# Graph attention kernel: a row sum taken from ScalarE to VectorE, and one step of the block's tail moved

## The diff under test

The four partial sums of adj of a row (`pair_adj_sum`) were added by a ScalarE activation that accumulates into column D of `y`, with semaphore `total_ready` for the store of the row. Now VectorE adds them with a reduce in `finish_max`, and adds 1.0 into column D of `y` in step 1 of the tail; the store waits for `y_ready` alone, and the second layer's square roots take the column without a bias. Step 3 of the tail, which reads `acc` and adds into `y`, goes from place (3, 1) to place (3, 0): from behind `low_from_psum` and `mask` of step 3 to between `mark` and `low_from_psum`.

```diff
--- before.py
+++ after.py
@@ -187,6 +187,7 @@
     row_max = sb("row_max", [P, SLOTS], F32)
     exp_bias = sb("exp_bias", [P, SLOTS], F32)
     present = sb("present", [P, SLOTS], F32)
+    adj_sum = sb("adj_sum", [P, SLOTS], F32)
     exp_sum = sb("exp_sum", [P, SLOTS], F32)
     exp_inv = sb("exp_inv", [P, SLOTS], F32)
     factor = sb("factor", [P, SLOTS], F32)
@@ -250,15 +251,13 @@
     tail = sem("tail")
     slots_free = sem("slots_free")
     y_ready = sem("y_ready")
-    total_ready = sem("total_ready")
 
     X_PARTS = [(-3, 5), (-3, 7), (-2, 3), (-2, 5)]
     BY_DVE = 2
     REST = (QUARTERS - BY_DVE) * QUARTER // BLOCKS
     REST_AT = {(-2, 6): range(0, REST // 2), (-1, 0): range(REST // 2, REST)}
     TAIL_STEPS = 5
-    TOTAL_AT = 4
-    TAIL = {(1, 0): (0,), (1, 1): (1,), (2, 1): (2,), (3, 1): (3,), (4, 1): (4,), (5, 0): (5,)}
+    TAIL = {(1, 0): (0,), (1, 1): (1,), (2, 1): (2,), (3, 0): (3,), (4, 1): (4,), (5, 0): (5,)}
 
     def number(r, off):
 
@@ -349,8 +348,6 @@
 
         def put_row(r, off):
             sp.wait_ge(y_ready, number(r, off) + 1)
-            sp.sem_inc(carried, 1)
-            sp.wait_ge(total_ready, number(r, off) + 1)
             sp.sem_inc(carried, 1)
             sp.dma_start(y_rows[bass.ds(number(r, off) * P, P), :],
                          y[:, off % SLOTS, :]).then_inc(y_free[off % SLOTS], 16)
@@ -483,18 +480,8 @@
             await_place(act, r, off, k, BY_PE, PE_PLACES)
             act.activation(pe_hi[:, pe_place(off, k), :], turned[:, :], ACT.Copy).then_inc(hi_ready, 1)
 
-        def total_adj(r, off):
-
-            u, b = off % SLOTS, number(r, off)
-            act.wait_ge(x_loaded[u], 16 * uses(r, off))
-            act.wait_ge(adj_summed, PAIRS * (b + 1))
-            act.activation(pair_adj_sum[:, u, :], pair_adj_sum[:, u, :], ACT.Identity,
-                           accum_out=y[:, u, D:D + 1]).then_inc(total_ready, 1)
-
         def period(r, off, t):
             for k in range(STEPS):
-                if k == TOTAL_AT and does(t, 0):
-                    total_adj(r, off)
                 if (t, k) in X_PARTS:
                     x_high_part(X_PARTS.index((t, k)))
                 o, there, kk = ahead(off, t, k, HIGH_AHEAD)
@@ -588,6 +575,7 @@
             dve.wait_ge(masked, PAIRS * b + PAIRS)
             dve.tensor_reduce(row_max[:, u:u + 1], pair_max[:, u, :], AX_X,
                               ALU.max).then_inc(max_found, 1)
+            dve.tensor_reduce(adj_sum[:, u:u + 1], pair_adj_sum[:, u, :], AX_X, ALU.add)
             dve.wait_ge(max_found, b + 1)
             dve.tensor_scalar(present[:, u:u + 1], row_max[:, u:u + 1], MASKED / 2,
                               gains[:, 1:2], ALU.is_gt, ALU.mult)
@@ -612,11 +600,12 @@
                                   ALU.add).then_inc(tail, 1)
             elif n == 1:
                 dve.reciprocal(exp_inv[:, u:u + 1], exp_sum[:, u:u + 1]).then_inc(tail, 1)
+                dve.wait_ge(x_loaded[u], 16 * uses(r, off))
+                dve.tensor_scalar(y[:, u, D:D + 1], adj_sum[:, u:u + 1], 1.0, None, ALU.add)
             elif n == 2:
                 dve.tensor_scalar(factor[:, u:u + 1], exp_inv[:, u:u + 1],
                                   present[:, u:u + 1], None, ALU.mult).then_inc(tail, 1)
             elif n == 3:
-                dve.wait_ge(x_loaded[u], 16 * uses(r, off))
                 dve.wait_ge(multiplied, STEPS * b + STEPS)
                 dve.scalar_tensor_tensor(out=y[:, u, 0:D], in0=acc[off % 2][:, 0:D],
                                          scalar=factor[:, u:u + 1], in1=y[:, u, 0:D],
@@ -765,7 +754,6 @@
     stats = sb("stats1", [P, BLOCKS, 6], F32)
     mean_var = sb("mean_var1", [P, BLOCKS, 2], F32)
     eps = sb("eps", [P, 1], F32)
-    one = sb("one", [P, 1], F32)
     root = sb("root1", [P, BLOCKS, 1], F32)
     rstd = sb("rstd1", [P, BLOCKS, 1], F32)
 
@@ -904,8 +892,7 @@
                 act.wait_ge(inverted_in, q - Y_BUFS + 1)
             if q == 0:
                 act.wait_ge(eps_ready, 1)
-            act.activation(root_in[:, u, :, 0:1], y_in[:, u, :, D:D + 1], ACT.Sqrt,
-                           bias=one[:, 0:1])
+            act.activation(root_in[:, u, :, 0:1], y_in[:, u, :, D:D + 1], ACT.Sqrt)
             act.activation(root_in[:, u, :, 1:2], y_in[:, u, :, D + 2:D + 3], ACT.Sqrt,
                            bias=eps[:, 0:1]).then_inc(rooted_in, 1)
 
@@ -952,8 +939,7 @@
                     high_part(r, o, kk)
                 if k == ROOT_AGAIN_AT and has(t, 0):
                     act.wait_ge(x1_loaded, 16 * (n + 1))
-                    act.activation(root_again[:, :, 0:1], x1[:, :, D:D + 1], ACT.Sqrt,
-                                   bias=one[:, 0:1])
+                    act.activation(root_again[:, :, 0:1], x1[:, :, D:D + 1], ACT.Sqrt)
                     act.activation(root_again[:, :, 1:2], x1[:, :, D + 2:D + 3], ACT.Sqrt,
                                    bias=eps[:, 0:1]).then_inc(rooted_again, 1)
                 if not has(t, -1):
@@ -1071,7 +1057,6 @@
         return period
 
     def prepare(dve):
-        dve.memset(one[:, :], 1.0)
         dve.memset(eps[:, :], EPS).then_inc(eps_ready, 1)
         vector_periods(dve)(0, -1, -1)
```

## The computation

```python
def _L0_gnn_ref(inputs, adj, H_v):
    scores = jnp.squeeze(inputs @ H_v, -1)
    mask = adj != 0.0
    logits = jnp.where(mask, adj * scores[None, :], neg)
    m = jnp.max(logits, axis=1, keepdims=True)
    e = jnp.where(mask, jnp.exp(logits - m), 0.0)
    s = jnp.sum(e, axis=1, keepdims=True)
    return (e / jnp.where(s > 0, s, 1.0)) @ inputs

def _L1_gnn_ref(x, adj, W):
    A_hat = adj + jnp.eye(adj.shape[0], dtype=adj.dtype)
    d_inv_sqrt = jnp.sum(A_hat, axis=1) ** (-0.5)
    A_norm = d_inv_sqrt[:, None] * A_hat * d_inv_sqrt[None, :]
    return jax.nn.relu(A_norm @ (x @ W.T))

x = _layernorm(x + _L0_gnn_ref(x, adj, L0_gnn_H_v), axis=-1)
x = _layernorm(x + _L1_gnn_ref(x, adj, L1_gnn_W), axis=-1)
```

## Where the time went without the edit

| | |
|---|---|
| median of 3 runs | 3201.22 us (3199.11 to 3201.6) |
| profiled execution | 3199.11 us, span 3197.3 us |
| PE busy | 3112.2 us, 97% |
| DVE busy | 2419.7 us, 76% (over 95% in the first layer, about half in the second) |
| ACT busy | 2174.0 us, 68% |
| POOL busy | 1627.2 us, 51% |
| L491 on ACT, 150 to 1700 us | ACTIVATE x61, mean 196 ns; ACTIVATION_READ_ACCUMULATOR x61, mean 190 ns |
| L484 on ACT, 150 to 1700 us | idle before it 102.4 us, of which 98.1 us ended by a transpose |

### Profiler output for the unedited kernel

How to read it: one execution, slowest core, us unless ns; L and a number is a source line. 1 busy time by engine, 2 the same in 40 slices (tenths; PEclk the granted TensorE clock), 3 DMA queues, 4 the chain that set the end, 5 groups by cost and what they waited for, 6 DMA issues and landing times.

```text
span 3197.3 us, 55024 instructions
## 1 busy us (share of the span) xinstructions
PE 3112.2 (97%) x21348; PEld 2694.4 (84%) x21348; DVE 2419.7 (76%) x3136; ACT 2174.0 (68%) x2393; POOL 1627.2 (51%) x758
## 2 busy tenths in 40 slices
PE   2899999999999999999999999999999999999998
PEld 1789898989888989888898888888888888888887
DVE  7999999999999999999995855445544555455444
ACT  6999999999999999999995543444444444444443
POOL 3999999999999999999992000000000000000000
PEclk9999999999999999999999999999999999999999
DMA  7889898989899999989886755555555655555553
GB/s 269 215 239 240 239 236 234 238 231 235 241 242 233 238 235 243 228 234 238 243 224 185 278 198 198 198 198 192 198 191 199 208 197 198 198 198 191 192 200 119
DMA packets 532573, 696.29 MB, mean 218 GB/s; under 512 B 416688, under 2 KB 466288, under 8 KB 466288
## 3 DMA queue, kind: packets, MB, share of 16 engines
q1 hardware_dynamic: 532336, 692.97, 74.3%
HBM read 575.28 MB, written 16.94 MB: 185 GB/s over the span
## 4 chain that ended last, share of the span: by engine, by line
PE 94%; ACT 1%; DVE 1%; POOL 1%; DMA 1%; SPq 1%; issue 0%; DVEq 0%; ACTq 0%; POOLq 0%
PE acc L717 40%; PE absent L1111 14%; PE absent L1114 14%; PE absent L1117 14%; PE turned L691 9%; PE turned L1090 2%; POOL logits L419 1%; DMA logits<-in_x 1%; ACT x_parts L455 0%; ACT logits L438 0%; SPq L338 0%; DVE edges_lo L1004 0%; SPq L365 0%; PE turned L679 0%; DVE rest L989 0%
## 5 line engine op out<-in xcount | busy, mean ns | idle before, releaser
L419 POOL TENSOR_TENSOR logits<-logits,scores 128x2048 f32<-128x2048 f32 x256 | 1170.9, 4575 | 122.2 <-ACT logits L438 76.6
L1004 DVE TENSOR_TENSOR edges_lo<-edges,edges_hi 128x1024 fp32r<-128x1024 f32 x512 | 627.9, 1227 | 678.2 <-ACT edges_hi L927 676.8
L927 ACT ACTIVATE edges_hi<-edges 128x1024 fp32r<-128x1024 f32 x512 | 541.0, 1060 | 800.1 <-PE absent L1117 800.1
L717 PE MATMUL acc<-x_parts,pe_hi 128*128 128x256 f16 x5120 | 854.2, 273 | 0.0
L1111 PE MATMUL absent<-edges_hi,support 128*128 128x512 f32 x2048 | 800.1, 391 | 2.6 <-DVE support L996 2.5
L1114 PE MATMUL absent<-edges_lo,support 128*128 128x512 f32 x2048 | 796.8, 389 | 0.0
L1117 PE MATMUL absent<-edges_hi,support 128*128 128x512 f32 x2048 | 796.8, 389 | 0.0
L717 PE MATMUL acc<-x_parts,pe_lo 128*128 128x256 f16 x2560 | 698.5, 273 | 0.0
L891 POOL MEMSET passed<- 128x1 f16 x240 | 24.6, 103 | 1307.4 <-DMA edges<-in_adj_turned 1307.4
L574 DVE TENSOR_SCALAR absent<-logits 128x2048 f32<-128x2048 f32 x256 | 585.7, 2288 | 7.7 <-DVE pair_max L582 0.5
L582 DVE CUSTOM_DVE_ANT_0 logits<-logits,absent 128x2048 f32<-128x2048 f32 x256 | 584.6, 2284 | 0.2
(11 more groups left out here) (93 smaller groups left out, 2330.4 us busy)
## 6 DMA issues: line engine op xcount, KB each, us to landing
logits<-in_adj SPq DMA_DIRECT2D x256, 1024.0 KB, 5.7
edges<-in_adj_turned SPq DMA_DIRECT2D x256, 1024.0 KB, 4.8
rest<-y_rows SPq DMA_DIRECT2D x32, 520.0 KB, 5.6
y_rows<-y SPq DMA_DIRECT2D x64, 130.0 KB, 3.2
logits<-in_x SPq DMA_DIRECT2D x4, 2048.0 KB, 16.9
y<-in_x SPq DMA_DIRECT2D x64, 128.0 KB, 2.6
out<-rest SPq DMA_DIRECT2D x16, 512.0 KB, 3.0
scores<-scores_row SPq DMA_DIRECT2D x4, 1024.0 KB, 7.7
```

The lines of the kernel that those rows point to most:

```text
L419: pool.tensor_tensor(chunk(o + 1, k, 2), chunk(o, k, 2), scores[:, k * GROUP:(k + 2) * GROUP], ALU.mult).then_inc(scaled, 1)
L717: mm = pe.matmul(acc[off % 2][:, 0:D], weights[:, tile], x_parts[:, j, part, :], start=(j == 0 and weights is hi and part == 0), stop=(j = ...
L927: act.activation(high[:, k % RING, :], edges[:, c % PLACES, k % 2 * GROUP:(k % 2 + 1) * GROUP], ACT.Copy).then_inc(hi_ready, 1)
L1004: dve.tensor_tensor(low[:, k % RING, :], edges[:, k // 2 % PLACES, k % 2 * GROUP:(k % 2 + 1) * GROUP], high[:, k % RING, :].bitcast(F32), ...
```

## Expected

VectorE, with its loop through TensorE and ScalarE, was taken to set the period, about 25.6 us. Added work 0.1 plus move 0.28 is 0.38 us, times 63 periods 24 us: 3225 us, range 3206 to 3238.

## Timing with the edit

The kernel now needs 0.68% more time.

| | before | after |
|---|---|---|
| median | 3200.16 us (3197.5 to 3201.6) | 3221.43 us (3220.66 to 3222.0) |
| span of the profiled execution | 3197.3 us | 3220.1 us |

The ratio is 1.0068, with a 95% interval from 1.0055 to 1.0081: 21.3 us slower. The last `pe_lo` subtraction of the first layer starts at 1726.7 us before and at 1749.7 us after, so the 22.8 us of the spans arise in the first layer.

What follows compares the result with a forecast made beforehand.

Steps and rivals of the forecast that it cites:

- The loop: First layer: VectorE closes a loop through TensorE and ScalarE; a delay at the first subtraction travels round to 908.60.
- VectorE sets the length of the period: First 64 periods, attention layer: VectorE, busy 295.89 of 300 us, with its loop sets a period of about 25.6 us.
- The size of the move: Multiply-add moved ahead of the subtraction on VectorE: a delay of 0.25 to 0.39 us per period, say 0.28.
- The size of the two added instructions: Reduce over four columns and addition to one column on VectorE: 0.05 us each, 0.1 us per period.
- The ScalarE instructions: Two short ScalarE instructions removed per block, run while ScalarE waited for a transpose anyway: nothing given for them.

## Review

### Why the prediction was right: the order on VectorE costs 21 us, the added work nothing

The main cause is the move of the multiply-add ahead of the subtraction `low_from_psum` of step 3. With that one edit alone the kernel took 3223.4 us against 3199.1 us; with everything else of the change and the multiply-add left in its old place it took 3197.9 us. With the multiply-add one place further on than in the change, just behind the subtraction, it took 3198.1 us.

**The loop.** The prediction said that VectorE, through TensorE and ScalarE, closes a loop that sets the period, and that one delayed subtraction goes once round it. That holds. The subtraction reads the PSUM tile `turned`, and the next transpose may write it only after that. The loop can be added up from starts in the traces, for one period. These are subtractions and a copy in the kernel before:

```profile
913.50 1.01 ACT L484 ACTIVATE pe_hi<-turned 128x1024 f16<-128x1024 f32 x1
914.53 1.23 DVE L600 TENSOR_TENSOR pe_lo<-turned,pe_hi 128x1024 f16<-128x1024 f32 x1
...
926.67 1.22 DVE L600 TENSOR_TENSOR pe_lo<-turned,pe_hi 128x1024 f16<-128x1024 f32 x1
```

VectorE works from the subtraction at 914.53 to that at 926.67 us, 12.14 us without idle time to speak of. From such a subtraction (901.04) through the transpose to the copy on ScalarE (903.50) it is 2.46 us. ScalarE then works through three copies with gaps of at most 0.09 us, and the subtraction that follows the third (913.50) starts at 914.53: 11.03 us. The sum is 25.63 us, the period. These are two subtractions and a copy in the changed kernel (VectorE L588, ScalarE L481):

```profile
1214.04 1.23 DVE L588 TENSOR_TENSOR pe_lo<-turned,pe_hi 128x1024 f16<-128x1024 f32 x1
...
1240.07 1.22 DVE L588 TENSOR_TENSOR pe_lo<-turned,pe_hi 128x1024 f16<-128x1024 f32 x1
```

```profile
1239.03 1.00 ACT L481 ACTIVATE pe_hi<-turned 128x1024 f16<-128x1024 f32 x1
```

VectorE's part, 1214.04 to the subtraction at 1226.57, is 12.53 us, longer by the 0.39 us of the multiply-add; the other two are 2.46 us (to 1229.03) and 11.04 us (to 1240.07). The sum is 26.03 us. In the old order the multiply-add lay in the part of the period that ScalarE's work fills, and VectorE had time for it; in the new order it lies in the part that VectorE sets.

**VectorE sets the length of the period.** This was half the truth. VectorE was busy 295.9 us of 300, but only from the subtraction at 914.53 to the one at 926.67 does it set the pace while ScalarE waits. The rest is the 2.46 us through TensorE and the 11.03 us of ScalarE, which was busy only 278 us of 300. In those 11.03 us VectorE and ScalarE were nearly level in the kernel before: an extra instruction of 0.34 us behind the mask lengthened the period by 0.30 us, to 3219.3 us in all. After the move VectorE had room there: the same extra instruction, 0.33 us a period, left the time at 3224.6 us.

TensorE itself was nearly level with the loop, which the prediction passed over. It was busy 299.28 us of 300, about 0.06 us short of each period. The profile of the kernel before lists one wait of its transpose for a subtraction, of 0.2 us, where that of the changed kernel lists 60; but the transpose at 902.40 started 0.15 us after the subtraction's end (902.25), as the one that waited does in the changed kernel (1227.78 to 1227.93), so by these starts the subtraction released it in both. That is why a delay in the loop cost its full time here, but a shorter loop could by these figures have gained only about 0.06 us a period (an estimate; no run shortened it).

**The size of the move.** The prediction saw that the step is 0.39 us (904.39 to 904.78 in the kernel before), then counted 0.28 us, without a row for the part left out. No part of it was taken up on the way round: a period of 26.03 less one of 25.64 us is 0.39 us. Only the first 60 periods differ in this way, which makes 23.4 us, and the spans differ by 22.8 us; the prediction multiplied by 63. This term was put 0.11 us too low.

**The size of the two added instructions.** The prediction put 0.05 us on each. They cost nothing that can be measured: with the sum on VectorE, the two ScalarE instructions gone and the old order the ratio was 0.9996 (0.9986 to 1.0006). Each stands between an instruction and the wait for that instruction's result, and fits into the 0.19 us that lay there already. This term was put 0.1 us too high, and the two errors, 0.11 and 0.10 us, cancel by luck: the forecast of 3225 us against 3221.4 us looks better than its terms. By its terms the sum on VectorE alone would have taken 3206 us, and it took 3197.9 us.

The Trainium skill, Perfetto Trace Analysis, section Optimizing Scalar/DVE Operations, says of the fixed overhead of a VectorE or ScalarE instruction that its profiled latency is about twice the time for which the engine is busy, since the half that acknowledges the write overlaps the next instruction. The trace agrees: an independent short instruction of 0.16 us lets the next one start 0.07 to 0.08 us later (1001.09 to 1001.17, 1020.59 to 1020.66). The Trainium skill, VectorE: DVE Perf Modes, section The DRAIN you can't avoid, has a measurement of chained copies in which a semaphore between two VectorE instructions costs nothing extra. For these short instructions the starts here differ: one with a wait on the result starts 0.19 us after the one it waits for (898.53 to 898.72 in the kernel before), and the added instruction fits into this difference. No run takes the wait itself out, so that the wait is what makes the 0.19 us is not shown.

**The ScalarE instructions.** The prediction gave nothing for the two instructions that were removed, 0.39 us a block by their durations, since ScalarE ran them ahead of a copy for which it waited anyway. The runs agree: without them, and with the two added VectorE instructions, the kernel was as fast as before, 3197.9 against 3199.1 us. They were not taken out alone; that they cost nothing rests on the 0.46 us that ScalarE still waited, behind them, for the transpose (the copy at 903.50).

### What to carry to other kernels

- Look for the instruction of a busy engine that releases another engine, and keep work that nobody waits for behind it. Here 0.39 us in the wrong place cost 0.39 us in each of some 60 periods, and one place further on nothing.
- Two engines that are both over 90% busy can take turns in setting the pace. Add up the loop from start to start over one period before asking what an added or moved instruction costs; look for free time in the part that another engine sets, and measure it: here it held the 0.39 us multiply-add and hardly more.
- A place between an instruction and the wait for its result can take a short instruction that depends on neither. Here two of 0.13 and 0.15 us cost at most 0.01 us each in the timeline.

### What was not expected of the hardware

A VectorE instruction on one column that waited for the result of the one before it started 0.19 us after that one, an independent one after 0.07 to 0.08 us, so that added instructions with durations of 134 and 147 ns came to 0.00 to 0.01 us in the timeline.
